# A selective scan beside a recurrent cell: the cell's gated state moved behind the scan, and the long product ahead of the cell's second half

## The chip, the cores and the metric

The kernel runs on one core of a Trainium2 chip. The time is the device time of the whole program in microseconds (us); 43,864 instructions were recorded in the profiled execution.

## What is computed

A decoder of two layers works on x, 8 sequences of 256 tokens of width 256, with a context of the same shape. Its first two steps are recurrences over the tokens; everything behind them (a quantised feed-forward, two attentions, a mixture of experts) is untouched here.

```python
# step 1: selective scan, d_inner 512, d_state 16
def step(h, inp):
    x_t, dt_t, B_t, C_t = inp
    A_bar = 1.0 + A[None] * dt_t[..., None]
    h = A_bar * h + (B_t[:, None, :] * dt_t[..., None]) * x_t[..., None]
    return (h, jnp.sum(C_t[:, None, :] * h, axis=-1))
...
# step 2: a recurrent cell on the output of step 1
def step(carry, xs):
    r, state = carry
    r = decay * r + kt * vt
    inp = (qt * r).reshape(B, D) @ Wi.T + bi
    gate = jax.nn.sigmoid(inp @ Wg.T + bg)
    blended = gate * state + (1.0 - gate) * inp
    state = jnp.tanh(blended @ A.T + inp @ Bm.T)
    return ((r, state), state @ Wo.T + bo)
```

## The kernel before

The 256 tokens are cut into NCH = 4 chunks of TC = 64. The front part of the kernel runs in five stages, s = 0 to 4. Stage s does the selective scan of chunk s (for s < 4) and, beside it, the recurrent cell of chunk s - 1 (for s > 0). Between the stages stand dense products and normalisations.

The scan of a chunk is 64 steps, one for each pair of a state (16) and a quarter of d_inner (4). A step handles 128 channels by 8 sequences by 64 tokens, a tile of 128 x 512. ScalarE makes the decay factors into a bank (L663) and puts the entry state in (L667), VectorE makes the driving term dbx (`drive`, L1150) and runs the scan (L1195), GpSimd multiplies the result by C (`contract`, L1670), and TensorE adds that product to one of four banks with an fp32 product by the identity (`accumulate`, L1768), which it runs as two passes of 512 columns.

The cell of a chunk is also 64 steps, one a token, each needing the last. VectorE multiplies the gate by the state of the token before, once rounded to fp16 (gs, L1181) and once in fp32 (gsf, L1182), and takes the difference as a second half (`second_half`, L1146), which waits for the write of gsf. TensorE puts the part that needs no state into a bank with three products (`stateless`, L1741), adds 12 products of 8 columns on the first half and then 8 on the second half (`transition`, L1748). ScalarE takes tanh into s_cur (L678) and into the stored states (L680).

Each engine runs its own program in order; the orders are written out by hand in functions called `steps`, with eight steps in a loop body (u = 0 to 7) and the last eight unrolled. In a step of stages 1 to 3, VectorE does gs, gsf, second half, scan, drive of the next scan. Ahead of the scan it waits for five semaphores: decay factors, entry state, saved state of an earlier scan, GpSimd's contraction and dbx. TensorE does `stateless` and `cell` of step j + 1 (12 products, then 8), then `accumulate` of step j. GpSimd's contraction of step j waits for the second half of step j + 1, so that it starts with the next scan. ScalarE does the decay of step j + 1, the two tanh of step j, and saves the last column of scan j. SyncE loads the rows of B and C for four steps at a time.

In stage 4 there is no scan. After the 8 products TensorE does a filler product of 512 columns into a free bank, and VectorE sums a part of the feed-forward's raw weights in three of eight steps (L1186), behind the second half.

Of the kernel before, what the change touches and what calls it, by code (L numbers as in the profile page):

```python
# [9 lines left out]
ALU = mybir.AluOpType  # L10
# [6 lines left out]
NCH = 4  # L17
TC = S // NCH
# [3 lines left out]
NS = 16  # L22
# [128 lines left out]
def build_program(nc, dr):  # L151
    ctx = ExitStack()
    with ctx:
# [3 lines left out]
        def ps(name, shape, dt=F32):  # L157
            return ctx.enter_context(nc.psum_tensor(name, shape, dt))

        def sem(name):  # L160
            return ctx.enter_context(nc.semaphore(name))
# [36 lines left out]
        s_cur = fsb("s_cur", [P, 2, KD * B])  # L198
        gsf = fsb("gsf", [P, KD * B])
        gs2 = fsb("gs2", [P, 2, KD * B], FP16)  # L200
# [14 lines left out]
        gsc = work4[:, 3, :].rearrange("p (t c) -> p t c", t=TC)  # L215
# [19 lines left out]
        dbx = fsb("dbx", [P, 2, B, TC])  # L235
        scan_out = fsb("scan_out", [P, 4 * CC])
        hh = scan_out[:, 0:2 * CC].rearrange("p (a b t) -> p a b t", a=2, b=B)
# [60 lines left out]
        gbank = [ps(f"gbank{j}", [P, 512]) for j in range(2)]  # L298
# [18 lines left out]
        bc_loaded = [sem(f"bc_loaded{j}") for j in range(2)]  # L317
        head_stored = sem("head_stored")
        head_loaded = sem("head_loaded")
        dbx_ready = sem("dbx_ready")  # L320
        entry_ready = sem("entry_ready")
        gsf_done = sem("gsf_done")
# [4 lines left out]
        abar_ready = sem("abar_ready")  # L327
        scans = sem("scans")
        h_saved = sem("h_saved")
        hc_ready = sem("hc_ready")  # L330
        h_in = sem("h_in")
        hc_used = sem("hc_used")
        gs_first = sem("gs_first")
        gs_ready = sem("gs_ready")
        chain_mm = sem("chain_mm")
        tanh_done = sem("tanh_done")
# [93 lines left out]
        def btc(ap):  # L430

            return ap.rearrange("p (b t) -> p b t", b=B)
# [584 lines left out]
        def _(dve):  # L1017
# [123 lines left out]
            for s in range(NCH + 1):  # L1141
                def second_half(tt):

                    dve.wait_ge(gs_first, tt + 1)
                    dve.wait_ge(gsf_done, tt + 1)
                    dve.tensor_tensor(gs2[:, 1, :], gsf[:, :], gs2[:, 0, :], ALU.subtract).then_inc(gs_ready, 1)  # L1146

                def drive(u):

                    dve.tensor_tensor(dbx[:, u % 2, :, 1:], btc(um[:, u % 4, :])[:, :, 1:], btc(bc[:, u // 4 % 2, 0, :])[:, :, 1:],  # L1150
                                      ALU.mult).then_inc(dbx_ready, 1)

                def entries():

                    dve.wait_ge(head_loaded, 16 * (s + 1))
                    dve.wait_ge(h_saved, 64 * s + 2)
                    shape = [P, NS, ND, B]
                    at_0 = lambda ap: btc_all(ap)[:, :, :, 0:1].rearrange("p d b o -> p (o d) b").rearrange("p (o d) b -> p o d b", o=1)
                    btc_all = lambda ap: ap[:, :, :].rearrange("p d (b t) -> p d b t", b=B)
                    coef = a_coef[:, :].rearrange("p (n d o) -> p n d o", d=ND, o=1)  # L1160
                    e4 = entry[:, :, :].rearrange("p (n d) b -> p n d b", d=ND)
                    h4 = hstate[:, :, :].rearrange("p (n d) b -> p n d b", d=ND)
                    p4 = hh[:, 0].rearrange("p b t -> p (b t)").rearrange("p (n d b) -> p n d b", n=NS, d=ND)
                    b4 = b_head[:, :, :].rearrange("p n (o b) -> p n o b", o=1)
                    own.did(dve.tensor_tensor(p4, at_0(um).broadcast_to(shape), b4.broadcast_to(shape), ALU.mult))
                    own.did(dve.tensor_tensor(e4, at_0(ee).broadcast_to(shape), coef.broadcast_to(shape), ALU.mult))
                    own.wait()
                    link(dve.scalar_tensor_tensor(e4, e4, 1.0, h4, ALU.add, ALU.mult))
                    own.did(dve.tensor_tensor(e4, e4, p4, ALU.add))  # L1169
                    own.wait()  # L1170
                    dve.sem_inc(entry_ready, 1)

                def steps(i, last):
                    for u in range(8):
                        j = 8 * i + u
                        tt = 64 * (s - 1) + j
                        if s:

                            dve.wait_ge(tanh_done, tt + 1)
                            g = gsc[:, bass.ds(j, 1), :].rearrange("p o c -> p (o c)")  # L1180
                            dve.tensor_tensor(gs2[:, 0, :], g, s_cur[:, (u + 1) % 2, :], ALU.mult).then_inc(gs_first, 1)  # L1181
                            dve.tensor_tensor(gsf[:, :], g, s_cur[:, (u + 1) % 2, :], ALU.mult).then_inc(gsf_done, 1)  # L1182
                            second_half(tt)
                        if s == NCH and u < 3:

                            own.did(dve.tensor_reduce(wpart[:, u, bass.ds(i, 1)], w_raw[:, u, bass.ds(W8 * i, W8)], AX.X, ALU.add,  # L1186
                                                      apply_absolute_value=True))
                        if s < NCH:
                            jj = 64 * s + j
                            dve.wait_ge(abar_ready, jj + 1)  # L1190
                            dve.wait_ge(h_in, jj + 1)
                            dve.wait_ge(h_saved, jj + 1)
                            dve.wait_ge(hc_ready, jj + 4)
                            dve.wait_ge(dbx_ready, jj + 1)
                            dve.tensor_tensor_scan(hh[:, u % 2].rearrange("p b t -> p (b t)"), gbank[u % 2][:, :],  # L1195
                                                   dbx[:, u % 2].rearrange("p b t -> p (b t)"), 0.0,
                                                   ALU.mult, ALU.add).then_inc(scans, 1)
                        if s < NCH:
                            if not (last and u == 7):
                                if u % 4 == 3:  # L1200

                                    dve.wait_ge(bc_loaded[(u // 4 + 1) % 2], 16 * ((NS // 2) * s + i + 1 + (u == 7)))
                                drive(u + 1)

                if s < NCH:
                    entries()
                    dve.wait_ge(bc_loaded[0], 16 * ((NS // 2) * s + 1))
                    drive(0)
                else:
                    dve.wait_ge(in_b1, 16 * 3)  # L1210
                with dve.Fori(0, NS // 2 - 1) as i:
                    own.enter(i, 3 * (s == NCH))
                    steps(i, False)
                    own.leave(NS // 2 - 1)
                steps(NS // 2 - 1, True)
                if s < NCH:
# [56 lines left out]
                    for m in range(KD):  # L1273
                        dve.wait_ge(pf_ready, KD * s + m + 1)
                        c = slice(m * B, (m + 1) * B)
# [408 lines left out]
        def _(pe):  # L1684
# [47 lines left out]
            for s in range(NCH + 1):  # L1732
# [4 lines left out]
                def stateless(j, u):  # L1737

                    pe.wait_ge(st_copied, TC * (s - 1) + j + 1)
                    for q in range(3):  # L1740
                        pe.matmul(cbank[u % 2][:, 0:16], identb[:, :], pparts[:, bass.ds(j, 1), q, :].rearrange("p o c -> p (o c)"),  # L1741
                                  start=q == 0, stop=False, skip_group_check=True)

                def transition(u, g, parts):
                    for m in range(KD):
                        for k in range(KD):
                            for a in parts:
                                ins = pe.matmul(cbank[u % 2][:, m * B:(m + 1) * B], a_parts[a][:, k, m * P:(m + 1) * P],  # L1748
                                                gs2[:, g, k * B:(k + 1) * B], start=False,
                                                stop=(g == 1 and k == KD - 1 and a == parts[-1]), skip_group_check=True)  # L1750
                    return ins
# [1 line left out]
                def filler():  # L1753
                    pe.matmul(gbank[0][:, :], identb[:, :], a_parts[0][:, :, :].rearrange("p k n -> p (k n)"), start=True, stop=True)

                def cell(j, u):

                    pe.wait_ge(gs_first, TC * (s - 1) + j + 1)
                    transition(u, 0, (0, 1, 2))
                    pe.wait_ge(gs_ready, TC * (s - 1) + j + 1)  # L1760
                    transition(u, 1, (0, 1)).then_inc(chain_mm, 1)
                    if s == NCH:
                        filler()
# [7 lines left out]
                def steps(i, last):  # L1771
                    for u in range(8):
                        j = 8 * i + u
                        if s and not (last and u == 7):
                            stateless(j + 1, u + 1)
                            cell(j + 1, u + 1)
                        if s < NCH:
                            accumulate(j, u)

                if s:  # L1780
                    stateless(0, 0)
                    cell(0, 0)
                with pe.Fori(0, NS // 2 - 1) as i:
                    steps(i, False)
                steps(NS // 2 - 1, True)
# [450 lines left out]
```

## Time and profile before

| | us |
|---|---|
| median of 3 runs | 2292.3 (2288.71 to 2294.51) |
| the profiled execution | 2290.62, of which the span of the profile is 2288.8 |
| stage 0, first scan to last | 123.8 |
| stage 1 | 153.2 |
| stage 2 | 153.6 |
| stage 3 | 153.6 |
| stage 4, the cell alone | about 87 |
| mean granted clock of TensorE | 0.868 of 2.4 GHz |

The profile comes from one execution. A row names the line, engine and operation, its output and inputs, and times; PE is TensorE's product stream and PEld its weight loads, DVE is VectorE, ACT ScalarE, POOL GpSimd, SP SyncE. A name with q behind it (DVEq) is the engine's sequencer. What stands in brackets at the end of a row of the timeline is the idle time ahead of it and what ended it. Records of matmuls have modelled ends that overlap, so spacings are read from start to start. The program's names for tiles are kept in the rows: gs is the pair of halves, scan_out both the scan's result and its contraction, gbank the decay factors, cbank the cell's bank, ybank the accumulators.

### The profile page before, as it was taken

How to read it: one execution, taken by the hardware profiler on the slowest of the kernel's cores; microseconds unless marked ns; L12 is line 12 of the kernel's file. 1: busy time of each engine (PE TensorE's matmuls, PEld its weight loads, DVE VectorE, ACT ScalarE, POOL GpSimd, SP SyncE). 2: the span in 40 equal slices, each digit the busy share in tenths (PEclk: the TensorE clock that was granted, in tenths of full speed). 3: DMA queues.
4: the chain of work that ended last, by engine and by line, in shares of the span. 5: the costliest groups of instructions: out<-in, count | busy, mean ns of one | idle time of the engine just before them, and what ended most of it. 6: DMA issues, size and time to landing. Idle time of an engine off the chain costs nothing.

```text
span 2288.8 us, 43864 instructions
## 1 busy us (share of the span) xinstructions
PE 1911.7 (84%) x13522; PEld 1223.5 (53%) x13522; DVE 1506.6 (66%) x4077; ACT 975.0 (43%) x3093; POOL 324.8 (14%) x261
## 2 busy tenths in 40 slices
PE   6668788888877876946599889789999997899997
PEld 2114444444534444623366566456666665788886
DVE  5997887788778864468678777446666665233342
ACT  3442454355335522237556555244445543122222
POOL 1660454055305520000000000000000000000000
PEclk9889888978888886577679898799999999899998
DMA  5211121112112201050000000000000000000000
GB/s 174 68 56 39 38 55 37 49 47 55 28 31 55 55 19 65 0 198 1 0 1 1 1 1 0 1 5 6 5 5 5 5 5 1 1 5 9 5 9 10
DMA packets 30472, 65.83 MB, mean 29 GB/s; under 512 B 3676, under 2 KB 10716, under 8 KB 28968
## 3 DMA queue, kind: packets, MB, share of 16 engines
q1 hardware_dynamic: 30376, 64.67, 9.5%
q8 instruction: 45, 0.74, 0.1%
q14 instruction: 51, 0.42, 0.1%
HBM read 60.21 MB, written 2.36 MB: 27 GB/s over the span
## 4 chain that ended last, share of the span: by engine, by line
PE 55%; DVE 22%; issue 11%; ACT 5%; POOL 4%; DVEq 1%; DMA 1%; SPq 0%; ACTq 0%; POOLq 0%
PE gbank L1688 22%; PE ybank L1688 9%; DVE dbx L1150 4%; PE ybank L1768 4%; POOL scan_out L1670 4%; PE cbank L1748 4%; PE gbank L2061 3%; PE cbank L2047 2%; PE cbank L1957 2%; PE gbank L1971 2%; PE ybank L2036 2%; DVE scan_out L1195 2%; PE ybank L1943 2%; ACT s_cur L678 1%; DVE gs L1181 1%
## 5 line engine op out<-in xcount | busy, mean ns | idle before, releaser
L1768 PE MATMUL ybank<-scan_out,ident 128*128 128x512 f32 x512 | 368.0, 811 | 128.1 <-POOL scan_out L1670 127.1
L1670 POOL TENSOR_TENSOR scan_out<-scan_out,bc 128x512 f32<-128x512 f32 x256 | 323.7, 1265 | 508.3 <-DVE gs L1146 391.6
L1195 DVE TENSOR_TENSOR_SCAN scan_out<-gbank,dbx 128x512 f32<-128x512 f32 x256 | 313.3, 1224 | 35.5 <-ACT dbx L667 9.1
L1688 PE MATMUL ybank<-m_xmT,w 128*128 128x256 f32 x1024 | 232.9, 383 | 1.0 <-issue 1.0
L1688 PEld LDWEIGHTS ybank<-m_xmT,w 128*128 128x128 f32 x1024 | 191.7, 192 | 30.1 <-issue 1.3
L1768 PEld LDWEIGHTS ybank<-scan_out,ident 128*128 128x128 f32 x512 | 94.3, 230 | 209.3 <-POOL scan_out L1670 208.4
L1748 PE MATMUL cbank<-gs,a_part 128*128 128x8 f16 x5120 | 172.9, 167 | 30.7 <-DVE gs L1181 26.4
L663 ACT ACTIVATE gbank<-ee,a_coef 128x504 f32<-128x504 f32 x256 | 174.9, 683 | 6.9 <-issue 6.8
L1150 DVE TENSOR_TENSOR dbx<-um,bc 128x504 f32<-128x504 f32 x256 | 175.5, 685 | 0.7 <-DVE entry L1169 0.5
L1748 PEld LDWEIGHTS cbank<-gs,a_part 128*128 128x128 bf16 x5120 | 154.2, 100 | 36.3 <-DVE gs L1181 35.8
L1741 PEld LDWEIGHTS cbank<-pparts,identb 128*128 128x128 bf16 x768 | 67.6, 112 | 176.7 <-issue 164.9
L678 ACT ACTIVATE s_cur<-cbank 128x16 f32<-128x16 f32 x256 | 46.8, 183 | 259.8 <-PE cbank L1748 259.7
L819 ACT ACTIVATE x_e<-ybank,x_nm 128x256 f32<-128x256 f32 x256 | 117.5, 478 | 14.3 <-DVE x_nm L1404 12.2
L986 ACT ACTIVATE m_hT<-ybank 128x512 f32<-128x512 f32 x32 | 19.1, 597 | 235.4 <-PE ybank L1688 140.8
L819 ACT ACTIVATE a_e<-ybank,a_nm 128x128 f32<-128x128 f32 (+1 forms) x256 | 103.7, 422 | 5.3 <-DVE a_nm L1404 3.2
L684 ACT ACTIVATE hstate<-scan_out 128x8 f32 (+1 forms) x256 | 55.3, 216 | 114.5 <-DVE scan_out L1195 113.9
L1404 DVE TENSOR_REDUCE x_nm<-ybank 128x2 f32<-128x512 f32 x128 | 82.1, 683 | 25.9 <-PE ybank L2036 25.8
L1597 DVE TENSOR_TENSOR resb<-gbank,rows 128x256 f32<-128x256 f32 x16 | 6.0, 420 | 139.1 <-PE gbank L1688 139.1
L1957 PE MATMUL cbank<-ident,a_e 128*128 128x128 f32 x384 | 66.1, 317 | 31.8 <-DVE a_e L1418 31.8
L1404 DVE TENSOR_REDUCE a_nm<-ybank 128x1 f32<-128x128 f32 (+1 forms) x256 | 73.3, 348 | 17.9 <-PE ybank L1947 17.4
L1181 DVE TENSOR_TENSOR gs<-work,s_cur 128x16 f16<-128x16 f32 x256 | 43.8, 171 | 55.1 <-ACT s_cur L678 42.9
L1688 PE MATMUL gbank<-cT,w_xkv 128*128 128x256 f32 x256 | 70.2, 421 | 6.8 <-ACT x_kT L925 5.8
(268 smaller groups left out, 3465.3 us busy)
## 6 DMA issues: line engine op xcount, KB each, us to landing
bc<-bcd SPq DMA_DIRECT2D x64, 512.0 KB, 4.8
w<-in_w SPq DMA_DIRECT2D x1, 4096.0 KB
xTc<-in_xT SPq DMA_DIRECT2D x4, 512.0 KB, 4.4
ctxT<-in_ctxT SPq DMA_DIRECT2D x1, 2048.0 KB, 13.6
xtk<-in_x_tok SPq DMA_DIRECT2D x4, 512.0 KB, 9.5
x_tok<-x2c SPq DMA_DIRECT2D x32, 64.0 KB, 2.0
w_xkv<-in_w_xkv SPq DMA_DIRECT2D x1, 2048.0 KB, 11.6
w_o<-in_w_o SPq DMA_DIRECT2D x2, 1024.0 KB, 12.8
```

What stands on the lines that cost most here:

```text
L663: act.activation(abar(u)[:, :, 1:], btc(ee[:, u % 4, :])[:, :, 1:], ACT.Identity, scale=a_coef[:, bass.ds(j, 1)], bias=1.0).then_inc(abar_ ...
L678: act.activation(s_cur[:, u % 2, :], cbank[u % 2][:, 0:16], ACT.Tanh, scale=1.0 / GSC).then_inc(tanh_done, 1)
L819: ins = act.activation(w["e"][:, n % 4, lo:hi], banks[n % 4][:, lo:hi], ACT.Exp, bias=w["nm"][:, n, h:h + 1], accum_out=w["sm"][:, n, h:h ...
L1150: dve.tensor_tensor(dbx[:, u % 2, :, 1:], btc(um[:, u % 4, :])[:, :, 1:], btc(bc[:, u // 4 % 2, 0, :])[:, :, 1:], ALU.mult).then_inc(dbx_r ...
L1195: dve.tensor_tensor_scan(hh[:, u % 2].rearrange("p b t -> p (b t)"), gbank[u % 2][:, :], dbx[:, u % 2].rearrange("p b t -> p (b t)"), 0.0, ...
L1404: ins = dve.tensor_reduce(out, scores, AX.X, ALU.max, negate=True)
L1670: pool.tensor_tensor(hc[:, u % 2, :], hh[:, u % 2].rearrange("p b t -> p (b t)"), bc[:, u // 4, 1, :], ALU.mult).then_inc(hc_ready, 1)
L1688: ins = pe.matmul(out, lhs, rhs, start=start and q == 0, stop=stop and q == n - 1, skip_group_check=skip)
L1748: ins = pe.matmul(cbank[u % 2][:, m * B:(m + 1) * B], a_parts[a][:, k, m * P:(m + 1) * P], gs2[:, g, k * B:(k + 1) * B], start=False, stop ...
L1768: pe.matmul(ybank[u % 4][:, :], ident[:, :], hc[:, u % 2, :], start=False, stop=True, skip_group_check=True).then_inc(hc_used, 1)
L1957: ins = pe.transpose(banks[4 + n % 2][:, c], w["e"][:, n % 4, c], ident[:, :])
L2061: ins = pe.matmul(banks[6][f, (p % 2) * S:(p % 2 + 1) * S], w["v"][:, b.slot, kt, n * 64:(n + 1) * 64], w["pt"][:, n % 4, kt * S:(kt + 1) ...
```

## The change

On VectorE a step becomes: scan j; the waits for decay factors, entry state and saved state of scan j + 1; gs and gsf of cell step j + 1; (in stage 4, the sum of raw weights); drive j + 1; second half of step j + 1. Only the waits for the contraction and for dbx are left directly ahead of the scan. Ahead of the loop stand gs and gsf of step 0, drive 0, the second half of step 0 and the three waits for scan 0.

On TensorE `cell` is split into `cell_first` (12 products) and `cell_second` (8 products, and the filler in stage 4). A step becomes: `cell_second` of j + 1, `stateless` of j + 2, `cell_first` of j + 2, `accumulate` of j. Ahead of the loop stand both halves of step 0 and the first half of step 1. The other engines keep their programs.

```diff
--- before.py
+++ after.py
@@ -1170,44 +1170,64 @@
                     own.wait()
                     dve.sem_inc(entry_ready, 1)
+                def gated(j, u):
+
+                    tt = TC * (s - 1) + j
+                    dve.wait_ge(tanh_done, tt + 1)
+                    g = gsc[:, bass.ds(j, 1), :].rearrange("p o c -> p (o c)")
+                    dve.tensor_tensor(gs2[:, 0, :], g, s_cur[:, (u + 1) % 2, :], ALU.mult).then_inc(gs_first, 1)
+                    dve.tensor_tensor(gsf[:, :], g, s_cur[:, (u + 1) % 2, :], ALU.mult).then_inc(gsf_done, 1)
+
+                def scan(j, u):
+
+                    jj = TC * s + j
+                    dve.wait_ge(hc_ready, jj + 4)
+                    dve.wait_ge(dbx_ready, jj + 1)
+                    dve.tensor_tensor_scan(hh[:, u % 2].rearrange("p b t -> p (b t)"), gbank[u % 2][:, :],
+                                           dbx[:, u % 2].rearrange("p b t -> p (b t)"), 0.0,
+                                           ALU.mult, ALU.add).then_inc(scans, 1)
+
+                def scan_waits(j):
+
+                    jj = TC * s + j
+                    dve.wait_ge(abar_ready, jj + 1)
+                    dve.wait_ge(h_in, jj + 1)
+                    dve.wait_ge(h_saved, jj + 1)
+
                 def steps(i, last):
                     for u in range(8):
                         j = 8 * i + u
-                        tt = 64 * (s - 1) + j
-                        if s:
-
-                            dve.wait_ge(tanh_done, tt + 1)
-                            g = gsc[:, bass.ds(j, 1), :].rearrange("p o c -> p (o c)")
-                            dve.tensor_tensor(gs2[:, 0, :], g, s_cur[:, (u + 1) % 2, :], ALU.mult).then_inc(gs_first, 1)
-                            dve.tensor_tensor(gsf[:, :], g, s_cur[:, (u + 1) % 2, :], ALU.mult).then_inc(gsf_done, 1)
-                            second_half(tt)
+                        end = last and u == 7
+                        if s < NCH:
+                            scan(j, u)
+                            if not end:
+                                scan_waits(j + 1)
+                        if s and not end:
+                            gated(j + 1, u + 1)
                         if s == NCH and u < 3:
-
                             own.did(dve.tensor_reduce(wpart[:, u, bass.ds(i, 1)], w_raw[:, u, bass.ds(W8 * i, W8)], AX.X, ALU.add,
                                                       apply_absolute_value=True))
-                        if s < NCH:
-                            jj = 64 * s + j
-                            dve.wait_ge(abar_ready, jj + 1)
-                            dve.wait_ge(h_in, jj + 1)
-                            dve.wait_ge(h_saved, jj + 1)
-                            dve.wait_ge(hc_ready, jj + 4)
-                            dve.wait_ge(dbx_ready, jj + 1)
-                            dve.tensor_tensor_scan(hh[:, u % 2].rearrange("p b t -> p (b t)"), gbank[u % 2][:, :],
-                                                   dbx[:, u % 2].rearrange("p b t -> p (b t)"), 0.0,
-                                                   ALU.mult, ALU.add).then_inc(scans, 1)
-                        if s < NCH:
-                            if not (last and u == 7):
-                                if u % 4 == 3:
-
-                                    dve.wait_ge(bc_loaded[(u // 4 + 1) % 2], 16 * ((NS // 2) * s + i + 1 + (u == 7)))
-                                drive(u + 1)
+                        if s < NCH and not end:
+                            if u % 4 == 3:
+
+                                dve.wait_ge(bc_loaded[(u // 4 + 1) % 2], 16 * ((NS // 2) * s + i + 1 + (u == 7)))
+                            drive(u + 1)
+                        if s and not end:
+                            second_half(TC * (s - 1) + j + 1)
                 if s < NCH:
                     entries()
                     dve.wait_ge(bc_loaded[0], 16 * ((NS // 2) * s + 1))
-                    drive(0)
                 else:
                     dve.wait_ge(in_b1, 16 * 3)
+                if s:
+                    gated(0, 0)
+                if s < NCH:
+                    drive(0)
+                if s:
+                    second_half(TC * (s - 1))
+                if s < NCH:
+                    scan_waits(0)
                 with dve.Fori(0, NS // 2 - 1) as i:
                     own.enter(i, 3 * (s == NCH))
                     steps(i, False)
@@ -1753,10 +1773,13 @@
                 def filler():
                     pe.matmul(gbank[0][:, :], identb[:, :], a_parts[0][:, :, :].rearrange("p k n -> p (k n)"), start=True, stop=True)
-                def cell(j, u):
+                def cell_first(j, u):
                     pe.wait_ge(gs_first, TC * (s - 1) + j + 1)
                     transition(u, 0, (0, 1, 2))
+
+                def cell_second(j, u):
+
                     pe.wait_ge(gs_ready, TC * (s - 1) + j + 1)
                     transition(u, 1, (0, 1)).then_inc(chain_mm, 1)
                     if s == NCH:
@@ -1772,14 +1795,19 @@
                     for u in range(8):
                         j = 8 * i + u
                         if s and not (last and u == 7):
-                            stateless(j + 1, u + 1)
-                            cell(j + 1, u + 1)
+                            cell_second(j + 1, u + 1)
+                        if s and not (last and u >= 6):
+                            stateless(j + 2, u)
+                            cell_first(j + 2, u)
                         if s < NCH:
                             accumulate(j, u)
                 if s:
                     stateless(0, 0)
-                    cell(0, 0)
+                    cell_first(0, 0)
+                    cell_second(0, 0)
+                    stateless(1, 1)
+                    cell_first(1, 1)
                 with pe.Fori(0, NS // 2 - 1) as i:
                     steps(i, False)
                 steps(NS // 2 - 1, True)
```

## Rows read from the trace of the kernel before

**Rows 1.** The page, chain of work that ended last: share of the span by engine.

```profile
PE 55%; DVE 22%; issue 11%; ACT 5%; POOL 4%; DVEq 1%; DMA 1%; SPq 0%; ACTq 0%; POOLq 0%
```

**Rows 2.** Stretches: busy us (instructions) of PE, PEld, DVE, ACT, POOL; clock; DMA.

```profile
235.90:389.10 153.20, 123.22 (x1554) 70.02 (x1552) 137.46 (x315) 76.93 (x315) 78.45 (x62) 0.81 0.18 48
...
456.00:609.60 153.60, 126.60 (x1554) 70.95 (x1552) 137.29 (x315) 76.78 (x315) 78.46 (x62) 0.78 0.19 48
...
676.10:829.70 153.60, 122.98 (x1550) 69.88 (x1550) 137.28 (x315) 76.75 (x315) 78.44 (x62) 0.81 0.20 48
...
887.00:976.00 89.00, 80.82 (x1535) 58.71 (x1535) 37.65 (x217) 19.21 (x129) 0.00 (x0) 0.50 0.01 4
```

**Rows 3.** The scan's line: duration ns minimum, median, maximum; first and last start.

```profile
L1195 DVE TENSOR_TENSOR_SCAN scan_out<-gbank,dbx x256: 1223/1224/1226, 45.5 to 829.7; 128x512 f32<-128x512 f32 x128
```

**Rows 4.** Timeline, stage 1, full clock: start, duration, engine, line, operation, tiles, count.

```profile
249.50 1.13 PE L1768 MATMUL ybank<-scan_out,ident 128*128 128x512 f32 x2 [0.67 <-POOL scan_out L1670]
...
249.94 0.17 DVE L1181 TENSOR_TENSOR gs<-work,s_cur 128x16 f16<-128x16 f32 x1
250.02 0.17 DVE L1182 TENSOR_TENSOR gsf<-work,s_cur 128x16 f32<-128x16 f32 x1
...
250.29 0.17 DVE L1146 TENSOR_TENSOR gs<-gsf,gs 128x16 f16<-128x16 f32 x1
...
250.47 0.22 PE L1741 MATMUL cbank<-pparts,identb 128*128 x3
...
250.54 0.64 PE L1748 MATMUL cbank<-gs,a_part 128*128 128x8 f16 x20
250.54 1.26 POOL L1670 TENSOR_TENSOR scan_out<-scan_out,bc 128x512 f32<-128x512 f32 x1 [1.09 <-DVE gs L1146]
250.58 1.22 DVE L1195 TENSOR_TENSOR_SCAN scan_out<-gbank,dbx 128x512 f32<-128x512 f32 x1
251.22 0.18 ACT L678 ACTIVATE s_cur<-cbank 128x16 f32<-128x16 f32 x1 [0.72 <-PE cbank L1748]
...
251.72 0.66 DVE L1150 TENSOR_TENSOR dbx<-um,bc 128x504 f32<-128x504 f32 x1
...
252.30 0.17 DVE L1181 TENSOR_TENSOR gs<-work,s_cur 128x16 f16<-128x16 f32 x1
```

**Rows 5.** Timeline, stage 1, at half clock: the accumulate and what follows.

```profile
292.96 2.06 PE L1768 MATMUL ybank<-scan_out,ident 128*128 128x512 f32 x2
...
294.81 0.27 PE L1741 MATMUL cbank<-pparts,identb 128*128 x3
...
294.93 0.67 PE L1748 MATMUL cbank<-gs,a_part 128*128 128x8 f16 x20
```

**Rows 6.** Timeline, stage 4 (chain alone, half clock): one step with a reduction.

```profile
943.88 0.17 DVE L1181 TENSOR_TENSOR gs<-work,s_cur 128x16 f16<-128x16 f32 x1 [0.81 <-ACT s_cur L678]
...
944.11 0.74 PE L1748 MATMUL cbank<-gs,a_part 128*128 128x8 f16 x20
944.24 0.18 DVE L1146 TENSOR_TENSOR gs<-gsf,gs 128x16 f16<-128x16 f32 x1
944.41 0.42 DVE L1186 TENSOR_REDUCE wpart<-w  x1
...
944.89 0.18 ACT L678 ACTIVATE s_cur<-cbank 128x16 f32<-128x16 f32 x1 [1.06 <-PE cbank L1748]
...
945.24 0.17 DVE L1181 TENSOR_TENSOR gs<-work,s_cur 128x16 f16<-128x16 f32 x1 [0.40 <-ACT s_cur L678]
```

**Rows 7.** Stretches, TensorE alone: busy us (instructions), clock; stage 1, stage 4.

```profile
276.30:279.70 3.40, 3.40 (x27) 0.50 0.47 137
...
903.00:917.00 14.00, 12.84 (x248) 0.50 0.00 0
```

**Rows 8.** Stretch at the start of stage 2, columns as in rows 2.

```profile
454.00:464.00 10.00, 6.16 (x70) 3.57 (x71) 8.24 (x21) 5.33 (x21) 2.96 (x3) 0.50 0.01 2
```

**Rows 9.** The reduction's line in stage 4, as in rows 3.

```profile
L1186 DVE TENSOR_REDUCE wpart<-w x24: 411/420/421, 889.4 to 968.6; - x21, 128x1 f32<-128x256 f32 x3
```

## The prediction

> **What bounds the kernel now.** I read the chain of work that ended last first, to see how the bounds are spread: TensorE 55%, VectorE 22%, and 11% "issue", time in which an engine waited for nothing shown [rows 1]. The change touches only the front part, so the second view is the busy time by stage [rows 2]. Stages 1, 2 and 3 run 64 scan steps beside 64 chain steps; from first scan to last they take 153.20, 153.60 and 153.60 us, 63 periods each, so 2.436 us a step. VectorE is busy for 137 of these 153 us, TensorE for 123 to 127 at a mean granted clock of 0.78 to 0.81. Stage 4 (chain alone) is granted 0.50 throughout. The clock has two levels, 1.2 and 2.4 GHz, so 0.80 means about 40% of the time at 1.2 GHz.
>
> One step of stage 1 at the full clock, in order of time [rows 4], shows who is last. VectorE starts gs 249.94, gsf 250.02, second half 250.29, scan 250.58, drive (dbx) 251.72, next gs 252.30: 2.36 us. The first product that feeds tanh starts 250.54 and tanh at 251.22, while the gs that needs it starts only at 252.30, so TensorE's chain has about 0.9 us to spare (1.08 less tanh's 0.18). The bound is VectorE's own order. Two intervals in it are not work: gsf ends at 250.19 and the second half starts 0.10 later, for it waits on gsf's own write; and from second half to scan 0.29 pass for an instruction of 0.17, where five waits are queued. Where one instruction follows another without such waits (scan to drive, drive to gs), the next starts some 0.08 us before the last ends.
>
> **The change part by part.**
>
> VectorE. New order: scan, three waits, gs, gsf, drive, second half, two waits, scan. The write of gsf is now covered by the drive, and three waits by the scan (1224 ns, hardly varying, [rows 3]). Sum from [rows 4]: scan to gs 1.14 (as scan to drive before), gs to gsf 0.08, gsf to drive 0.09, drive to second half 0.58, second half to scan between 0.15 and 0.29 (I take 0.20: two waits in place of five, with the drive's own signal now close by). Together 2.09 us, 0.27 less than 2.36. The moved waits are on products of ScalarE made in the step before; queued behind them are gs and everything after it. In the trace ScalarE has its share done a scan earlier, so they cost nothing while the cover of the scan is there; without it they would give back up to 0.1 us. If VectorE stayed the bound, this would be a gain of 189 x 0.27 = 51 us.
>
> TensorE. This is where I expect the result to be decided. The old order of a step was: three stateless products, 12 products on gs, 8 on the second half, then the accumulate (the 512-column fp32 product of two passes). The new one is: 8 products of chain step j+1, stateless of j+2, 12 products of j+2, accumulate, and only then the 8 products of j+2. The engine runs in order. So between gs of a step and the tanh of the same step there now stand 12 products, **the whole accumulate**, and 8 products. The next gs needs that tanh, the 12 products after it need that gs, and the next accumulate stands behind these 12. Nothing in this loop can run beside the rest of it. Before, the accumulate ran while VectorE did drive and gs, outside the chain's way.
>
> The loop's length comes from stage 4, which is this very loop without the accumulate: gs 943.88 to gs 945.24, 1.36 us, at 1.2 GHz, with the 20 products started 0.23 after gs, tanh 0.78 after their start, the next gs 0.35 after tanh [rows 6]. The accumulate, from its start until the next product starts, takes 294.81 - 292.96 = 1.85 us at 1.2 GHz [rows 5] and 250.47 - 249.50 = 0.97 us at 2.4 GHz [rows 4]. So the new loop is 1.36 + 1.85 = 3.21 us at 1.2 GHz, and 1.36 + 0.97 less about 0.06 (20 small products 0.64 against 0.67 to 0.74) = 2.27 us at 2.4 GHz. Both exceed 2.09, so TensorE's loop takes the bound. Bounds at 1.2 GHz: if the weights of the accumulate are loaded under the small products, some 0.1 us goes (3.08); if leaving small products for the accumulate and back costs as much as the unexplained part of VectorE's old gap, 0.1 comes on top (3.3). I take 3.20.
>
> The clock then decides between 2.27 and 3.20. In the rows, the clock leaves the lower level behind stretches in which TensorE has no pause at all: 3.40 of 3.40 us busy [rows 7], long product and small ones back to back; the row stands for five such in stage 1, and the clock was up right behind each. Stage 4 has a pause in every step (12.84 of 14.00 us busy, [rows 7]), small products for the most part, and never rises. All three stages begin at 1.2 GHz, since TensorE is idle ahead of them; the start of stage 2 stands for the three [rows 8]. In the new kernel at 1.2 GHz the pause cannot close: from tanh's start to the first of the 12 products 0.57 us pass [rows 6], of which the stateless products fill some 0.1, in every step, because the loop itself is the bound. In the old kernel the lower clock removed the pause, and so ended itself; in the new one it lengthens the loop and keeps the pause. So I expect the stages to stay at 1.2 GHz from end to end.
>
> The Trainium skill, TensorE: Matmul & The Clock Gate, Part 1, has the throttled clock as the default, which activity releases; it speaks against a change that makes TensorE wait in every step. The rows agree with it as far as they go: pauseless stretches are followed by rises, stage 4 by none. Were the steady work of the new order activity enough in the rule's sense, the sum would be that of the second rival, 2265 us.
>
> Stages 1 to 3 together: 189 x (3.20 - 2.436) = +144.4 us.
>
> Stage 4. TensorE's order is unchanged here (first half, second half, filler). On VectorE the reduction of 0.42 us now stands between gsf and the second half in 24 of the 64 steps [rows 6, 9]. Before, the second half started 0.36 after gs, and its 8 products about 0.24 after that. Now it starts at about gs + 0.09 + 0.15 + 0.34 = gs + 0.58, so the chain is 0.22 us later: +5.3 us. If TensorE's 12 products were longer than I read, it would be 0.18 a time, 4.3 us; if the reduction waits for gsf, 0.33, 8 us. It was hidden behind tanh before and has no cover now.
>
> Between the stages: entering the dense products at 1.2 instead of 2.4 GHz, at the ends of stages 2 and 3, costs between 0 and 5 us by the old half-speed prices; I take 2. The start and end of each stage hold the same instructions as before: 0. Queues passed: SyncE's row loads and GpSimd's contraction are not moved; they wait on the contraction and on the second half, which still stands right before the scan. The contraction starts with the scan, as in [rows 4], and is over before the accumulate is reached.
>
> Sum: the profiled execution took 2290.6 us (span 2288.8). 2290.6 + 144.4 + 5.3 + 2 = 2442.3. The median of the runs is 2292.3, 1.7 above the profiled one, of which I add about half: **2443 us**.
>
> **The rivals.**
>
> Rival 1, the clock goes on alternating. The loop is TensorE's, but some 40% of the time is at 1.2 GHz as before. A step is then 1 / (0.6/2.27 + 0.4/3.20) = 2.57 us; 189 x 0.134 = +25, with stage 4's 5 and 2: 2323 us. For it: the same products are issued, and a step at 2.4 GHz is denser than before. Against: once at the lower level the pause is there in every step.
>
> Rival 2, on the other side, faster: the clock holds 2.4 GHz in the stages. The mechanism is the loop at 2.27 us against 2.436, in stages 1 to 3: 189 x -0.166 = -31, +5 in stage 4: 2265 us. It decides from the point at which fewer than about 15% of the steps run at 3.20 and the rest at 2.27 (2.27 + 0.15 x 0.93 = 2.41, which with stage 4's loss is the old time). For it: 2.27 is shorter than the old period. Against: the three stages start at the lower level.
>
> Rival 3, the change does what it says: the accumulate finds a place beside the chain and VectorE's 2.09 us bounds a step: 189 x (2.09 - 2.436) = -65, +5: 2231 us. Against it stands the program order of TensorE; only if the loop at 2.4 GHz were 0.18 shorter than read and the clock stayed up, would it come near.
>
> **How the numbers follow.** Forecast 0.77, rival 1 0.11, rival 2 0.05, rival 3 0.04, and 0.03 for a coincidence of mixed clock and shorter loop near the old time. The likeliest case alone spans 189 x (3.08 to 3.30 less 2.436), with its other terms 2418 to 2465. As it holds less than 8 in 10, the range is carried down over rival 1: 2310 to 2465. A measurement of this kernel can tell about 0.3% from no change. Faster 0.10, same 0.03, slower 0.87.
>
> **What would show each step.** Scan starts 3.2 us apart in stages 1 to 3, each stage about 202 us; TensorE's granted clock 0.50 in all three; VectorE idle some 0.9 us a step ahead of gs with tanh as releaser; in a step the 12 products, the accumulate and the 8 products in one row, tanh behind; second half right behind the drive, with no gap for gsf; stage 4 longer by 5 us with steps of 1.58 where the reduction stands. I would be wrong if the accumulate's record lay outside the interval gs to tanh, or if the granted clock in the stages were 0.8 or above.

## The result and the profile after

The changed kernel takes 2417.4 us (median of 4 runs, 2414.0 to 2432.0) against 2293.4 for the kernel before on the same chips; the ratio is 1.056, with a 95% interval of 1.051 to 1.060. The profiled execution took 2415.2 us, its span is 2413.4. So it is slower by about 124 us.

The stretches of stages 1 to 3 from first scan to last, and of stage 4 from first gs to last. The columns are busy us (instructions) of PE, PEld, DVE, ACT and POOL, then clock, DMA share and GB/s, as in [rows 2]:

```profile
237.00:436.00 199.00, 165.02 (x1561) 84.87 (x1562) 136.18 (x315) 75.39 (x315) 78.27 (x62) 0.50 0.15 37
503.80:703.40 199.60, 165.13 (x1561) 85.00 (x1562) 136.24 (x315) 75.38 (x315) 78.28 (x62) 0.50 0.15 37
770.90:970.60 199.70, 165.16 (x1561) 85.04 (x1562) 135.90 (x315) 75.58 (x315) 78.27 (x62) 0.50 0.15 37
1030.00:1118.00 88.00, 80.91 (x1509) 57.46 (x1510) 33.85 (x213) 18.24 (x124) 0.00 (x0) 0.50 0.00 0
```

Each of the three stages is 46 us longer, with nearly the same busy time on VectorE (136 against 137 us) and the granted clock at 0.50 from end to end, where [rows 2] have 0.78 to 0.81. The chain of work that ended last, in order of time, over one step of stage 1 (start, length, what):

```profile
301.06 0.19 DVE gs L1178
301.25 0.05 issue
301.30 0.48 PE cbank L1768 x12
301.78 1.91 PE ybank L1791 x2
303.69 0.21 PE cbank L1768 x8
303.90 0.02 issue
303.92 0.19 ACT s_cur L678
304.11 0.03 issue
304.14 0.07 DVEq L1178
304.21 0.05 issue
304.26 0.19 DVE gs L1178
```

The whole step is one chain, with the accumulate (ybank) between the 12 products and the 8. The timeline of the same step shows who waits. In brackets stand the idle time ahead and what ended it:

```profile
301.06 0.18 DVE L1178 TENSOR_TENSOR gs<-work,s_cur 128x16 f16<-128x16 f32 x1 [1.01 <-ACT s_cur L678]
301.16 0.17 DVE L1179 TENSOR_TENSOR gsf<-work,s_cur 128x16 f32<-128x16 f32 x1
301.24 0.68 DVE L1150 TENSOR_TENSOR dbx<-um,bc 128x504 f32<-128x504 f32 x1
...
301.30 0.48 PE L1768 MATMUL cbank<-gs,a_part 128*128 128x8 f16 x12 [0.52 <-DVE gs L1178]
...
301.63 2.06 PE L1791 MATMUL ybank<-scan_out,ident 128*128 128x512 f32 x2
...
301.83 0.17 DVE L1146 TENSOR_TENSOR gs<-gsf,gs 128x16 f16<-128x16 f32 x1
302.02 1.22 DVE L1186 TENSOR_TENSOR_SCAN scan_out<-gbank,dbx 128x512 f32<-128x512 f32 x1
...
303.48 0.40 PE L1768 MATMUL cbank<-gs,a_part 128*128 128x8 f16 x8
...
303.92 0.18 ACT L678 ACTIVATE s_cur<-cbank 128x16 f32<-128x16 f32 x1 [1.98 <-PE cbank L1768]
```

VectorE now stands idle for 1.01 us ahead of gs, released by tanh. The new order on it works as meant: the second half starts 0.59 after the drive, with no gap for gsf, and the scan 0.19 after the second half, where [rows 4] have 0.29.

From the scan starts and the gs starts of the two traces, the 124.6 us between the spans divide so: stages 1 to 3 45.9, 46.0 and 46.1, together 138.0; stage 4 2.9; between the stages 0.8, 1.0 and 0.4; ahead of stage 1 1.1; and everything behind stage 4, code that is the same in both, **19.6 less**. That last part goes with the clock: from the last gs of stage 4 to the end the mean granted clock was 0.91 before and 0.93 after. The stretch that holds most of it, the same 636 VectorE instructions in each kernel, first before and then after:

```profile
1242.50:1505.30 262.80, 224.31 (x1470) 147.79 (x1470) 170.73 (x636) 128.88 (x496) 0.00 (x0) 0.84 0.00 1
```
```profile
1385.30:1631.80 246.50, 204.24 (x1470) 135.30 (x1470) 169.11 (x636) 128.62 (x496) 0.00 (x0) 0.94 0.00 0
```

### The profile page after: what moved, and what is told of

The parts are those of the page before. It is cut to its first block, busy times and chain, and to the rows that moved or that the text cites. A ratio compares the mean times of both kernels' runs of the same rounds, so it can differ in the third digit from the quotient of the medians.

```text
span 2413.4 us, 43890 instructions
## 1 busy us (share of the span) xinstructions
PE 2015.5 (84%) x13522; PEld 1253.7 (52%) x13522; DVE 1498.0 (62%) x4077; ACT 970.7 (40%) x3093; POOL 324.3 (13%) x261
## 3 DMA queue, kind: packets, MB, share of 16 engines
HBM read 60.21 MB, written 2.36 MB: 26 GB/s over the span
## 4 chain that ended last, share of the span: by engine, by line
PE 65%; DVE 18%; issue 8%; ACT 7%; DVEq 1%; DMA 1%; SPq 0%; ACTq 0%; POOL 0%; POOLq 0%
PE gbank L1708 20%; PE ybank L1791 15%; PE ybank L1708 8%; PE cbank L1768 7%; PE gbank L2089 2%; PE cbank L2075 2%; PE ybank L2064 2%; ACT s_cur L678 2%; DVE gs L1178 2%; DVE dbx L1150 2%; PE cbank L1985 2%; PE gbank L1999 2%; PE ybank L1971 1%; DVE scan_out L1186 1%; DVE a_e L1438 1%
## 5 line engine op out<-in xcount | busy, mean ns | idle before, releaser
L1791 PE MATMUL ybank<-scan_out,ident 128*128 128x512 f32 x512 | 480.0, 1040 | 43.8 <-POOL scan_out L1690 43.5
L1768 PEld LDWEIGHTS cbank<-gs,a_part 128*128 128x128 bf16 x5120 | 206.9, 108 | 382.5 <-issue 226.7
L1768 PE MATMUL cbank<-gs,a_part 128*128 128x8 f16 x5120 | 219.8, 171 | 130.2 <-DVE gs L1178 121.7
L1791 PEld LDWEIGHTS ybank<-scan_out,ident 128*128 128x128 f32 x512 | 118.8, 287 | 112.2 <-POOL scan_out L1690 111.5
L1985 PE MATMUL cbank<-ident,a_e 128*128 128x128 f32 x384 | 60.8, 297 | 35.9 <-DVE a_e L1438 35.9
L2075 PE MATMUL cbank<-ident,x_e 128*128 128x128 f32 x512 | 67.8, 275 | 8.9 <-DVE x_e L1438 8.9
```

The lines of the kernel that those rows point to most:

```text
L1791: pe.matmul(ybank[u % 4][:, :], ident[:, :], hc[:, u % 2, :], start=False, stop=True, skip_group_check=True).then_inc(hc_used, 1)
L1985: ins = pe.transpose(banks[4 + n % 2][:, c], w["e"][:, n % 4, c], ident[:, :])
L2075: ins = pe.transpose(banks[4 + n % 2][:, kt * S + h * P:kt * S + (h + 1) * P], w["e"][:, n % 4, h * S + kt * P:h * S + (kt + 1) * P], iden ...
```

## Experiments

**Which engine's order.** The two halves of the change can be made apart, since neither program counts on the other's order.

VectorE's part alone keeps the old calls on TensorE:

```diff
 # TensorE, steps
-                            cell_second(j + 1, u + 1)
-                        if s and not (last and u >= 6):
-                            stateless(j + 2, u)
-                            cell_first(j + 2, u)
+                            stateless(j + 1, u + 1)
+                            cell(j + 1, u + 1)
```

> VectorE's new order alone, TensorE's program as before. Theory (the loss is TensorE's order: the accumulate stands between gs and tanh): no loss. Scans about 2.1 us apart at the full clock and 2.5 to 2.7 at half; with some 40% at half about 2.3 on the mean, so near 2270 us (2250 to 2290). Rival (VectorE's moved waits and the second half behind the drive are the loss): scans 3 us apart or more and 2400 us or more.

Measured: 2290.2 us (median of 10), ratio 1.001, interval 0.998 to 1.004. The loss is gone, but so is the gain that I expected (near 2270). TensorE's part alone is the reverse edit, the new calls above with VectorE's old `steps`:

> TensorE's new order alone, VectorE's program as before. Theory: the whole loss: scans 3.2 us apart in stages 1 to 3, granted clock 0.50 through them, 2410 to 2440 us. Rival (VectorE's order is the loss): scans 2.4 us apart, near 2293 us.

Measured: 2426.2 us, ratio 1.060 (1.055 to 1.066). The first of its three stages, and the last:

```profile
237.30:435.90 198.60, 164.71 (x1569) 84.56 (x1566) 142.07 (x315) 75.50 (x315) 78.46 (x62) 0.50 0.16 37
...
774.30:973.50 199.20, 164.62 (x1561) 84.57 (x1561) 141.64 (x315) 75.42 (x315) 78.49 (x62) 0.50 0.15 37
```

This part carries the whole loss: its stages are within 0.5 us of those of the changed kernel.

**Is it the accumulate in the loop?** One edit shortens it, another moves it.

```diff
-                    pe.matmul(ybank[u % 4][:, :], ident[:, :], hc[:, u % 2, :], start=False, stop=True,
+                    n = 16 if s else 512
+                    pe.matmul(ybank[u % 4][:, 0:n], ident[:, :], hc[:, u % 2, 0:n], start=False, stop=True,
...
```

> The changed kernel with the accumulate of stages 1 to 3 cut to 16 of its 512 columns (the scan's output is then incomplete). Theory: the loop gs, 12 products, accumulate, 8 products, tanh falls from 3.2 to about 1.5 us, VectorE's order becomes the bound at 2.1 us a step whatever the clock (it may well stay at half): 189 x 1.07 less, near 2215 us. Rival (the low clock or the number of waits sets the step, not the place of the accumulate): steps stay above 2.6 us.

Measured: 2233.8 us (2 runs), ratio 0.976 (0.968 to 0.983). Its three stages:

```profile
235.50:371.60 136.10, 87.68 (x1562) 79.58 (x1562) 134.89 (x315) 77.19 (x315) 78.46 (x62) 0.50 0.22 54
439.10:575.30 136.20, 88.61 (x1562) 80.18 (x1562) 134.82 (x315) 77.68 (x315) 78.44 (x62) 0.50 0.21 54
643.70:780.50 136.80, 88.59 (x1562) 80.33 (x1562) 135.79 (x316) 77.28 (x315) 78.42 (x62) 0.50 0.22 54
```

With the low clock unchanged the step falls from 3.2 to 2.14 us (median), and VectorE is busy for 135 of 136 us. So the length of the accumulate, and not the low clock by itself, set the step, and 2.14 us is what VectorE's new order costs when nothing else holds it. The expectation was near 2215 us and a step of 2.1; the three stages came out 189 us shorter together, not 202.

```diff
                             stateless(j + 2, u)
+                        if s < NCH:
+                            accumulate(j, u)
+                        if s and not (last and u >= 6):
                             cell_first(j + 2, u)
-                        if s < NCH:
-                            accumulate(j, u)
```

> The changed kernel with one call moved: accumulate of j ahead of the 12 products of j + 2 in place of behind them. Theory: the accumulate is out of the loop from gs to tanh; steps as in the run with VectorE's part alone, 2.1 us at the full clock, 2.5 to 2.7 at half, the clock alternates again, 2250 to 2290 us. Rival (splitting the cell's products is itself the loss): 2400 us or more.

Measured: 2293.7 us (median of 10, 2277 to 2315), ratio 1.002 (0.998 to 1.005). That is just above the 2250 to 2290 that I expected: moving one call takes the whole loss away, but brings no gain, as with VectorE's part alone.

**Why VectorE's part alone gains nothing.** Its steps are shorter where the clock is up, 2.21 to 2.23 us on the mean against 2.39 to 2.40 in the kernel before (counting steps that begin and end at one level of the clock), yet its three stages last as long as before or longer. The first two:

```profile
235.10:393.70 158.60, 136.98 (x1550) 73.98 (x1550) 136.49 (x315) 76.82 (x315) 78.59 (x62) 0.70 0.20 47
462.80:616.90 154.10, 127.93 (x1550) 71.34 (x1550) 135.96 (x316) 77.13 (x315) 78.61 (x62) 0.78 0.18 48
```

The clock is lower than in [rows 2] in the first (0.70 against 0.81) and equal in the second, and a step at half clock is longer: 2.75 to 2.81 us on the mean, against 2.51 to 2.53 in the kernel before. The timeline of VectorE's part alone there:

```profile
289.63 1.27 POOL L1690 TENSOR_TENSOR scan_out<-scan_out,bc 128x512 f32<-128x512 f32 x1 [1.86 <-DVE gs L1146]
...
290.95 2.08 PE L1788 MATMUL ybank<-scan_out,ident 128*128 128x512 f32 x2 [0.20 <-POOL scan_out L1690]
...
292.95 0.67 PE L1768 MATMUL cbank<-gs,a_part 128*128 128x8 f16 x20
...
293.66 0.18 ACT L678 ACTIVATE s_cur<-cbank 128x16 f32<-128x16 f32 x1 [1.66 <-PE cbank L1768]
...
293.99 0.18 DVE L1178 TENSOR_TENSOR gs<-work,s_cur 128x16 f16<-128x16 f32 x1 [0.69 <-ACT s_cur L678]
...
294.77 0.17 DVE L1146 TENSOR_TENSOR gs<-gsf,gs 128x16 f16<-128x16 f32 x1
...
295.01 1.27 POOL L1690 TENSOR_TENSOR scan_out<-scan_out,bc 128x512 f32<-128x512 f32 x1 [1.60 <-DVE gs L1146]
```

This is a loop over two steps: contraction, accumulate, the cell's products, tanh, gs, second half, contraction. It takes 295.01 - 289.63 = 5.38 us, 2.69 a step, with the second half 0.78 behind gs, since the drive now stands between them; in the kernel before that distance was 0.35 ([rows 4]). Whether the clock is the rest of the cause was tried with filler products, which do no useful work but keep TensorE busy. They go behind the cell's 20 products, into columns of its bank that nothing reads, and a wait for the stored states stands ahead of them:

```diff
+                            if s < NCH:
+                                pe.wait_ge(st_copied, TC * (s - 1) + j + 3)
+                                for _ in range(2):
+                                    pe.matmul(cbank[u % 2][:, 16:512], identb[:, :],
+                                              a_parts[0][:, :, :].rearrange("p k n -> p (k n)")[:, 0:496],
+                                              start=False, stop=False, skip_group_check=True)
```

> VectorE's new order alone, with two filler products behind the cell's 20 in stages 1 to 3. If that part gained nothing only because more and longer steps fell to the half clock: a step 2.14 to 2.2 us throughout, 2225 to 2245 us. If its gain at the full clock is lost elsewhere too: 2265 us or more.

> The kernel before the change with two filler products behind the cell's 20 in stages 1 to 3. Theory: the full clock alone gives VectorE's old order, 2.36 us a step and a few steps longer, stages of 149 to 151 us in place of 153, so 2280 to 2290 us; the rest of the gain seen with fillers comes from VectorE's new order. Rival (the clock is all of the gain): 2240 us as with VectorE's part and fillers.

Measured: VectorE's part with two fillers 2240.3 us, ratio 0.980 (0.975 to 0.984); the kernel before with two fillers 2285.5 us, 0.998 (0.995 to 1.001). A stage of the first, then one of the second:

```profile
236.50:378.00 141.50, 134.01 (x1674) 67.55 (x1674) 136.18 (x315) 77.62 (x315) 78.62 (x62) 0.97 0.22 52
```
```profile
236.00:387.50 151.50, 133.80 (x1687) 67.82 (x1685) 135.79 (x312) 78.10 (x316) 78.50 (x62) 0.97 0.20 49
```

At the same granted clock of 0.97, VectorE's new order is worth some 11 us a stage (its stages last 141.5, 141.0 and 141.1 us from scan to scan, the other's 151.9, 152.6 and 152.5). The second of these expectations had stages of 149 to 151 us; they came out one to two microseconds above it. So VectorE's part is a real gain at the full clock, which its longer steps at half clock had eaten.

**Does the pause hold the clock down in the changed kernel?** One filler and then three were put into the changed kernel between the stateless and the 12 products, where TensorE waits for tanh and gs. In these two runs the fillers restart the bank (`start=True`) and so change what the cell computes; only their time is used.

> The changed kernel with one filler product of 496 columns in the pause in which TensorE waits for tanh and gs, in stages 1 to 3 (0.41 us at half clock, in a pause of about 0.5). If the pause is what keeps the clock down: the clock rises in part of the stages and a step there is 2.3 us; mean 2.6 to 2.9, 2310 to 2370 us. If the loop is 3.2 us at either clock, or the clock does not look at such products: 3.2 us a step, near 2417 us.

> The same with three filler products (1.24 us at half clock, more than the pause; 0.62 us at the full one). If the pause keeps the clock down and the loop is 2.27 us at the full clock: the clock comes up and stays, a step is 2.27 plus the 0.1 to 0.2 us by which the fillers overrun the pause, about 2.4 us, near 2275 us. If the clock stays down: 3.9 us a step, 2550 us.

Measured: 2432.9 us with one, ratio 1.062 (1.056 to 1.068), and 2236.1 us with three, 0.976 (0.971 to 0.982). Stage 1 with one filler, then with three:

```profile
237.50:436.50 199.00, 191.46 (x1623) 86.53 (x1624) 136.22 (x315) 75.33 (x315) 78.27 (x62) 0.50 0.15 37
```
```profile
235.60:376.40 140.80, 139.18 (x1747) 73.03 (x1748) 136.98 (x315) 77.78 (x315) 78.60 (x62) 0.98 0.20 53
```

One filler costs the stage nothing (it fits the pause) and changes nothing in it: my expectation that the clock would rise in part of the stage missed. Its longer time lies behind stage 4, in code that is the same. It does not close the pause either. In the timeline of that run about 0.1 us is left in each step between the end of the filler and the 12 products:

```profile
301.10 0.57 PE L1802 MATMUL cbank<-a_part,identb 128*128 128x496 bf16 x1
...
301.76 0.48 PE L1768 MATMUL cbank<-gs,a_part 128*128 128x8 f16 x12
```

With three the clock comes up within the first steps and stays, and a step takes 2.21 to 2.22 us at the full clock, against the 2.27 of the second rival and the 2.4 that I had given this run. The loop itself is thus about 0.15 us cheaper at the full clock than the old step of 2.36 us ([rows 4]); what made it a loss is that at half clock it is 3.2 us, and that in no stage did it leave that level.

**A version that keeps the gain.** The accumulate can run one step later, in the time in which TensorE waits for tanh and gs:

```diff
+                def late(i, us):
+                    for u in us:
+                        j = 8 * i + u
+                        end = us[-1] == 7
+                        if not (end and u == 7):
+                            cell_second(j + 1, u + 1)
+                        if not (end and u >= 6):
+                            stateless(j + 2, u)
+                        if us != (0,):
+                            accumulate(j - 1, u - 1)
+                        if not (end and u >= 6):
+                            cell_first(j + 2, u)
```

Step 0 runs ahead of the loop without its accumulate, the last accumulate behind it.

> The changed kernel with the accumulate of stages 1 to 3 one step later: accumulate of j - 1 between the stateless products and the 12 products, where it can run beside the scan. Theory: it is outside the loop from gs to tanh and waits for nothing, so the full clock gives VectorE's 2.14 us a step, and half clock TensorE's own 2.50 us of work without a pause, from which the clock rises as it did before; about 2.28 on the mean, 2250 to 2285 us. Rival (the clock, once VectorE's order is faster, stays down in any order): 2.5 us a step throughout, 2300 us or more.

> The late accumulate, and in stage 4 the reduction again behind the second half. Theory: stage 4 as before the change, about 3 us shorter than in the changed kernel (85.4 against 88.3 from first gs to last); the rest as in the late accumulate, so 2247 to 2282 us. Rival: the reduction's place is of no weight, 88.3 us.

Measured: 2252.7 us, ratio 0.984 (0.979 to 0.988), and with the reduction back behind the second half 2250.6 us, 0.983 (0.979 to 0.988). The late accumulate's stages:

```profile
235.50:378.80 143.30, 132.62 (x1560) 76.94 (x1560) 141.28 (x315) 77.48 (x315) 78.53 (x62) 0.85 0.22 52
445.30:588.70 143.40, 133.38 (x1560) 77.93 (x1560) 141.04 (x315) 77.80 (x315) 78.54 (x62) 0.84 0.22 52
658.20:804.10 145.90, 135.87 (x1560) 77.86 (x1560) 143.69 (x315) 77.59 (x315) 78.55 (x62) 0.81 0.21 51
```

The clock alternates as in the kernel before, and VectorE is busy for 141 of 143 us. Stage 4, from first gs to last, is 85.7 us with the reduction back against 88.4 without; in the whole time 2.7 us is too little to tell. Then fillers were added ahead of the accumulate, in the version with the reduction back (`for _ in range(2)` or `range(1)` with the same product as above):

> The late accumulate with the reduction back, and two filler products of 496 columns ahead of the accumulate in stages 1 to 3, written to columns of the cell's bank that nothing reads. Theory: they keep the clock up and fit beside VectorE's 2.14 us (TensorE's own work at the full clock 1.5 + 0.4): a step 2.15 to 2.2 us in nearly all steps, stages of 136 to 139 us in place of 144 to 146, near 2225 us (2215 to 2240). Rival (the fillers delay the chain by as much as the clock gives): 2245 us or more.

> The same with one filler product. Theory: fewer steps at half clock than with none, more than with two; a mean step between 2.15 and 2.28 us, 2225 to 2250 us. Rival: no difference from none, 2250 us.

Measured: 2234.1 us with two, ratio 0.978 (0.972 to 0.983); **2228.3 us with one, 0.973 (0.969 to 0.977)**. Stage 1 with one:

```profile
237.80:375.50 137.70, 125.91 (x1621) 79.03 (x1622) 136.05 (x316) 77.11 (x315) 78.50 (x62) 0.97 0.21 54
```

One filler already brings 0.97 here, with a median step of 2.14 us, VectorE's own; the second adds no clock and stretches the step to 2.20. Not all of the 62 us between this kernel and the one before is the change's: in the two traces 46 us lie in stages 1 to 3, and 17 us behind stage 4, in code that is the same.

## Why the prediction was right, and where it was not

- **TensorE's loop as the bound.** Forecast 3.21 us at 1.2 GHz from stage 4's loop plus the accumulate; measured 3.19 to 3.21 as the medians of the three stages. From the accumulate's start to the 8 products it is 1.85 us (301.63 to 303.48), as forecast. TensorE's part alone gives the same stages, and the short accumulate takes 1.06 us off the step.
- **The clock.** Forecast at 0.50 through all three stages; so it was. The Trainium skill, TensorE: Matmul & The Clock Gate, Part 1, calls the throttled clock the default that activity releases. The three-filler run agrees: it leaves the default, and the changed kernel does not. The run with one filler leaves the cause open in part. TensorE was recorded busy for 191.46 of 199.00 us there, and the clock still did not rise. A short pause was left in every step, so the forecast's reading, that a pause in each step keeps the clock down, is not refuted by it; but the three fillers both close the pause and add more long products, and no run separates the two.
- **The sum of stages 1 to 3.** Forecast +144.4, measured +138.0. The 3.20 was taken for all 63 periods of a stage. The first two are 2.07 and 2.22 us, before the loop is closed, and those of the unrolled last eight steps mostly 3.17.
- **Stage 4.** Forecast +5.3, measured +2.9. The term "gs + 0.58" for the second half was mis-sized: a step with the reduction shows it at gs + 0.54, and such steps last 1.52 us, not 1.58. The step at the turn of TensorE's loop, which took 1.46 to 1.48 before in all cases but the first, falls among them, so that not every such step is 0.16 us longer than it was.
- **Between the stages.** Forecast +2, measured 2.2; another 1.1 came ahead of stage 1, which I had put at nothing. That the 2 was met is luck: it was a choice between 0 and 5 with no row behind it, meant for the ends of stages 2 and 3, and 0.8 of the 2.2 lies at the end of stage 1.
- **Code that the change does not touch.** I had 0 here and it was -19.6, the largest error in the forecast. It is not an effect of the change in particular: from the last gs of stage 4 to the end, the traces of the kernels before and after and of every experiment but the one with the accumulate first, thirteen in all, take between 1294.3 and 1314.6 us. The kernel before is the longest of them, the one-filler run is at 1314.2, TensorE's part alone at 1301.1. The time follows the clock of that part: 1294.4 us at a mean granted clock of 0.93, 1304.4 at 0.92 (the kernel before with two fillers), 1314.6 at 0.91. Each kernel has one trace only, so whether this belongs to the kernel or to the execution is open; the 19 runs of the kernel before beside the first experiments alone spread from 2280.4 to 2299.0 us.
- **VectorE's order.** The new step was put at 2.09 us and is 2.14. The mis-sized term is gs to gsf, put at 0.08 and 0.14 in most steps of the short accumulate; the others came out within 0.02. The 51 us promised if VectorE stayed the bound appear where it does: with the short accumulate the three stages take 409.1 us against 460.4. But VectorE's order alone does not keep the bound there. "TensorE's chain has about 0.9 us to spare" holds for a step at the full clock only; at half clock the two-step loop through GpSimd and TensorE sets 2.69 us a step in VectorE's part alone, which measured no gain.
- **The rivals.** The second rival's loop, 2.27 us at the full clock, exists: 2.21 to 2.22, once fillers hold the clock. The third rival's step, 2.09 as I had it and 2.14 in fact, is reached when the accumulate is out of the loop.

The forecast of the profiled execution was 2442.3 and it took 2415.2. The 27 us are 19.6 of untouched code, 6.4 of the three stages and 2.4 of stage 4, less 1.3 from the starts and the gaps between stages. The median of 2417.4 even lies just below the 2418 at which the likeliest case alone began, though its steps and its clock came as forecast. It is inside the range because the range had been carried down for the first rival, which did not happen; that part is luck.

## What to carry to other kernels

When a long, independent instruction is moved on an in-order engine, write down the loop through that engine from result to result, and add up everything that stands in it; a split that frees the start of a chain can put the independent work into its middle. Price each loop at both clock levels, for a loop that pauses TensorE can stay at the lower one: here the same order is 2.21 us a step with the clock held up by three fillers and 3.2 without them. A bound read from one step at the full clock must be read again from a step at half clock before a gain is promised.

## What the runs showed of the hardware

- TensorE was recorded busy for 96% of a stage of 199 us (191.46 us, with one filler), with about 0.1 us of pause in each step, and the granted clock never left 0.50. In the late-accumulate order one filler product a step moved it from 0.84 to 0.97 (first stage, both with the reduction back).
- Products without use can pay: one filler a step took the late accumulate from 2250.6 to 2228.3 us. In the kernel before, two of them brought the clock to 0.97 and next to nothing in time, 0.998, since VectorE's old order set the step (2.36 us in the median).
- Unchanged code, 1300 us of it, varied by 20 us between the traces of thirteen kernels, and the longer times came with the lower mean granted clock (0.91 to 0.93).
- From second half to scan 0.29 us pass in most steps with five waits ahead of the scan, and 0.18 to 0.19 with two. Which of the three moved waits gives this, or their number, was not tested.
